# Starting the next batch's first two attention steps inside the tail of the batch before, with scalar evictions and earlier softmax sums

**Profiler page.** How to read it: one execution, slowest core, us unless ns; L and a number is a source line. 1 busy time by engine, 2 the same in 40 slices (tenths; PEclk the granted TensorE clock), 3 DMA queues, 4 the chain that set the end, 5 groups by cost and what they waited for, 6 DMA issues and landing times.

```text
span 3929.1 us, 79077 instructions
## 1 busy us (share of the span) xinstructions
PE 3401.4 (87%) x29449; PEld 2281.7 (58%) x29449; DVE 2842.7 (72%) x6189; ACT 1990.4 (51%) x4561; POOL 985.5 (25%) x1246
## 2 busy tenths in 40 slices
PE   3989889898888989889898988989889898988976
PEld 1556566566556656566565556656566565556654
DVE  5667776777777777776777777777776777777654
ACT  1545455464555546455464555546455464555522
POOL 4050410505023050411505023050411505023010
PEclk8999999999999999999999999999999999999976
DMA  2000000000000000000000000000000000000000
GB/s 66 1 28 2 23 10 15 18 2 28 4 23 10 6 26 2 23 10 15 17 2 28 4 23 9 7 25 2 23 10 15 17 2 28 4 23 7 7 19 3
DMA packets 53318, 57.34 MB, mean 15 GB/s; under 512 B 8848, under 2 KB 35280, under 8 KB 52944
## 3 DMA queue, kind: packets, MB, share of 16 engines
q1 hardware_dynamic: 52944, 52.30, 4.4%
HBM read 47.56 MB, written 4.72 MB: 13 GB/s over the span
## 4 chain that ended last, share of the span: by engine, by line
PE 51%; DVE 30%; issue 10%; ACT 6%; POOL 2%; DVEq 0%; DMA 0%; POOLq 0%; ACTq 0%
PE PS L1030 9%; PE PS L1055 8%; PE PS L1037 8%; DVE NMX L788 4%; PE PS L1192 3%; PE PS L1166 3%; PE PS L1115 3%; DVE WATT L895 2%; ACT ATT L572 2%; PE PS L1080 2%; PE PS L1177 2%; DVE ATT L811 2%; DVE MX L892 2%; DVE ATT L813 2%; PE PS L1230 2%
## 5 line engine op out<-in xcount | busy, mean ns | idle before, releaser
L572 ACT ACTIVATE ATT<-PS,NMX 128x512 f32<-128x512 f32 x1024 | 694.0, 683 | 549.8 <-DVE NMX L788 545.2
L788 DVE TENSOR_REDUCE NMX<-PS 128x1 f32<-128x512 f32 x1024 | 653.0, 679 | 326.4 <-PE PS L1030 325.2
L1037 PEld LDWEIGHTS PS<-ID,ATT 128*128 128x128 f32 x4096 | 449.4, 144 | 495.9 <-issue 444.8
L1037 PE MATMUL PS<-ID,ATT 128*128 128x128 f32 x4096 | 588.0, 285 | 88.8 <-ACT CXT L557 54.4
L1030 PE MATMUL PS<-QKT 64*128 64x512 f32 x2048 | 589.7, 654 | 84.8 <-ACT ATT L572 78.8
L499 POOL COPY GSIL<-REC 128x512 f32<-128x512 f32 x128 | 78.5, 613 | 2122.2 <-DVE REC L785 2122.2
L1055 PE MATMUL PS<-ATT,VE 128*64 128x128 f32 x8192 | 557.8, 278 | 7.5 <-DVE CXT L780 7.5
L1055 PEld LDWEIGHTS PS<-ATT,VE 128*64 128x64 f32 x8192 | 441.9, 138 | 60.7 <-issue 57.1
L648 ACT ACTIVATE WATT<-WATT 128x512 f32<-128x512 f32 x256 | 161.5, 631 | 450.4 <-DVE WATT L895 325.4
L796 DVE COPY ATT<-PS 128x512 f32<-128x512 f32 x512 | 349.3, 682 | 36.6 <-PE PS L1037 35.1
L580 ACT ACTIVATE ATT<-PS 128x512 f32<-128x512 f32 x512 | 303.8, 594 | 0.0
(11 more groups left out here) (190 smaller groups left out, 5680.7 us busy)
## 6 DMA issues: line engine op xcount, KB each, us to landing
X<-in_x SPq DMA_DIRECT2D x32, 256.0 KB, 2.9
X<-weights SPq DMA_DIRECT2D x64, 128.0 KB, 2.9
XN<-weights SPq DMA_DIRECT2D x64, 128.0 KB, 2.9
GSIL<-weights SPq DMA_DIRECT2D x64, 128.0 KB, 2.9
R<-weights SPq DMA_DIRECT2D x64, 128.0 KB, 2.9
out<-X1B SPq DMA_DIRECT2D x16, 256.0 KB, 2.4
WQKV<-in_wqkv SPq DMA_DIRECT2D x1, 768.0 KB, 4.4
WG<-in_wg_t SPq DMA_DIRECT2D x1, 576.0 KB, 5.7
```

What stands on the lines that cost most here:

```text
L572: act.activation(PR[:, u % NP, :], PS[:, plan.bank("scores", u), :], ACT.Exp, bias=NMX[:, u:u + 1], accum_out=SUM[:, u:u + 1]).then_inc(s. ...
L788: dv.tensor_reduce(NMX[:, u:u + 1], PS[:, plan.bank("scores", u), :], AX.X, ALU.max, negate=True).then_inc(s.neg_max, 1)
L1037: last = pe.transpose(PS[:, bank, k * P:(k + 1) * P], PR[:, v % NP, k * P:(k + 1) * P], ID[:, :])
```

**Old kernel.**

| what | value |
|---|---|
| median of three runs | 3929.61 us |
| the profiled execution's own time | 3931.28 us |
| its span, first to last instruction | 3929.1 us |
| mean granted TensorE clock | 0.962 of full speed |
| busy: TensorE, VectorE, ScalarE, GpSimd | 3401.4, 2842.7, 1990.4, 985.5 us |
| DMA engines, mean | 15 GB/s |

**Patch.** Two steps of the next pass (EARLY) are issued inside the tail, after steps 49 and 51, and the next pass's loop then begins at step 2; pieces of layer 1 keep their order and go two to a step in steps 2 to 31 and around the early steps. The transposed probabilities of steps 6 to 21 (evicted in steps 7 to 22) are all copied by ScalarE. The sums' turn and copy move to the end of the step that spreads them. A projection's bank is freed by a new semaphore behind L813.

```diff
 def evac_on_act(u):
-    return u % 2 == 0
+    return u % 2 == 0 or 0 <= u // 2 + LAG_T - (len(EARLY) + LEAD // 2) < PAIRS
+LEAD = 10
-SUMS = {NT * j + NT + 1: j for j in range(H // 2)}
+SUMS = {NT * j + NT: j for j in range(H // 2)}
+EARLY = {FIRST + 16: 0, FIRST + 18: 1}
-        def both(layer0, layer1):
+        def program(layer0, layer1):
+            def halves(part):
+                said = next(part, OVER)
+                yield said
+                if said == MID:
+                    next(part)
+            def moved(part):
+                return None if part is None or next(part, OVER) == OVER else part
+            heads = [layer0(plan) if plan.main or plan.ahead else None for plan in passes]
+            for i, plan in enumerate(passes):
+                head, tail = heads[i], layer1(plan) if plan.second else None
+                n = len(EARLY) if plan.main else 0
+                while head is not None or tail is not None:
+                    step = halves(head) if head is not None else iter(())
+                    if n < STEPS:
+                        tail = moved(tail)
+                        head = None if next(step, OVER) == OVER else head
+                        tail = moved(tail)
+                        next(step, None)
+                    else:
+                        head = None if next(step, OVER) == OVER else head
+                        next(step, None)
+                        tail = moved(tail)
+                    if n in EARLY and plan.ahead:
+                        step = halves(heads[i + 1])
+                        tail = moved(tail)
+                        next(step)
+                        tail = moved(tail)
+                        next(step, None)
+                    n += 1
...
                         yield MID
+                        if plan.main and n in SUMS:
+                            k = SUMS[n]
+                            act.wait_ge(s.sums_psum, past.sums_psum + k + 1)
+                            act.activation(CXT[:, k, :], PS[:, plan.bank("sums", k), :], ACT.Copy)\
+                                .then_inc(s.sums_copied, 1)
...
-                            ch.link(dv.tensor_tensor(T2.rearrange("p h (c d) -> p h c d", c=2),
+                            dv.tensor_tensor(T2.rearrange("p h (c d) -> p h c d", c=2),
...
+                                .then_inc(s.rope_read, 1)
+                            ch.wait()
+                            dv.wait_ge(s.rope_read, past.rope_read + p + 1)
...
                     elif kind == "proj":
-                        pe.wait_ge(s.rope_parts, past.rope_parts + i + 1)
+                        pe.wait_ge(s.rope_read, past.rope_read + i + 1)
...
                             last.then_inc(s.pv_psum, 1)
+                        if plan.main and n in SUMS:
+                            j = SUMS[n]
+                            pe.wait_ge(s.sums_spread, past.sums_spread + j + 1)
+                            bank = take(plan, "sums", j)
+                            for t in range(NT):
+                                last = pe.transpose(PS[:, bank, t * P:(t + 1) * P], RECB[:, t * P:(t + 1) * P], ID[:, :])
+                            last.then_inc(s.sums_psum, 1)
```

More of the change, by code:

```diff
@@ L30 @@
 NW = 8
-PAIRS = NW * QUAD // 2
 FF = 4 * HID
@@ L37 @@
 UNITS = H * NT
+PAIRS = NW * QUAD // 2
 GU = REP * NT
@@ L129, in __init__, with claim @@
         self.uses = uses
[L130 to L148, removed]
+    def claim(self, n):
+        uses = self.uses
+        if self.ahead and n == XTURN:
+            uses.append((self.index, "xn", 0))
+        if self.main and n < STEPS:
+            uses += [(self.index, "scores", 2 * n), (self.index, "scores", 2 * n + 1)]
+        if self.main and 0 <= n - LAG_T < STEPS:
+            uses += [(self.index, "probs", 2 * (n - LAG_T)), (self.index, "probs", 2 * (n - LAG_T) + 1)]
+        if self.main and n in SUMS:
+            uses.append((self.index, "sums", SUMS[n]))
+        if self.main and n == WEIGHTS:
+            uses.append((self.index, "weights", 0))
+        if n in self.turn:
+            uses.append((self.index, "turned", self.turn[n]))
+        if n in self.proj:
+            uses.append((self.index, "proj", self.proj[n]))
+        if self.main and n in MOE:
+            uses += [(self.index, "gate", MOE[n]), (self.index, "up", MOE[n])]
+        if self.ahead and n == LOGIT:
+            uses.append((self.index, "logits", 0))
     def bank(self, kind, i):
@@ L158, in plans @@
     uses, some = [], lambda b: b if 0 <= b < B else None
-    return [Plan(i, past, uses, some(i - 1), some(i), some(i - 2)) for i in range(B + 2)]
-LEAD = 10
+    passes = [Plan(i, past, uses, some(i - 1), some(i), some(i - 2)) for i in range(B + 2)]
+    for i, plan in enumerate(passes):
+        for n in range(len(EARLY) if plan.main else 0, SLOTS_A):
+            plan.claim(n)
+            if n in EARLY and plan.ahead:
+                passes[i + 1].claim(EARLY[n])
+    return passes
 OCOL = QUAD * WIN
@@ L544, in layer1 @@
                     yield
-                for plan in passes:
-                    both(layer0(plan) if plan.main or plan.ahead else None, layer1(plan) if plan.second else None)
+                program(layer0, layer1)
             @block.scalar
@@ L553, in layer0 @@
                     for n in range(SLOTS_A):
[L554 to L558, removed]
                         if plan.ahead and n == XTURN:
@@ L781, in layer0 @@
                                 .then_inc(s.ctxt_ready, 1)
-                        if plan.main and n + 1 in SUMS:
-                            r = PU * SUMS[n + 1]
+                        if plan.main and n in SUMS:
+                            r = PU * SUMS[n]
                             dv.wait_ge(s.exp_done, past.exp_done + r + PU)
@@ L1011, in layer0 @@
                     for n in range(SLOTS_A):
[L1012 to L1018, removed]
                         if plan.ahead and n == XTURN:
```

10 lines of the change are left out of this document (5 added, 5 removed).

**Forecast.** TensorE, busy 87% of the span, was taken as the bound through its waits and slow clock. Terms of -9.3 us a pass, -130.2 for fourteen, made -146.1 with the other passes: 3783 us, 8-in-10 range 3720 to 3867.

**Effect.** The kernel now needs 3.0% less time.

The changed kernel took 3812.32 us (median of four runs, 3809.10 to 3814.54) against 3930.39 for the kernel before: a ratio of 0.9699, 95% interval 0.9688 to 0.9711. The prediction was 3783 us, with a range of 3720 to 3867. The profiled execution took 3814.54 us, its span is 3812.1.

What follows compares the result with a forecast made beforehand.

Steps and rivals of the forecast that it cites:

- A: Last key turn to L1131: would hold steps 1 to 4 in place of 0 to 2; +3.1 us a pass.
- E: Rest of the tail after the expert steps: step 0's scores and a longer wait for quantising add 2.4 us a pass.
- B: Most of the attention steps: the wait for the sums' copy nearly goes; -3.0 us a pass.
- C: End of the attention, from the second gate product: shrinks from 15.3 to 4.9 us; -10.4 us a pass.
- D: Nine steps with projections and experts, bound by VectorE: quantise segments leave, gate products come in; -1.4 us a pass.
- Pass 16 and the first two: Passes outside the fourteen full ones: -7.9 us for pass 16, -8 us for passes 0 and 1 together.
- the second: Rival: shorter new waits each cost a slow stretch, +6 us a pass, 3867 us; chance 0.12.
- slow scores after L1255: Sign in the tail that the rival of slow stretches behind new waits holds; no size given.
- The first: Rival: the projection and expert steps are a latency chain, -3.9 us more a pass, 3728 us; chance 0.14.
- the third: Rival: ScalarE becomes the bound in the sixteen pair steps, 13.1 us for fifteen passes, 3980 us; chance 0.07.
- the wait of L1255: Sign of being right, in the tail behind quantising: this wait would be 1 to 2 us.
- The own range: Whole kernel: times from 3735 to 3840 us counted as the forecast itself, chance 0.64.

Runs made afterwards that it cites:

- e6: Kernel before with the sums' turn and copy moved, plus the new semaphore and wait on VectorE, bank release as before: 3890.07 us, 0.9899.
- e10: Kernel before with the earlier bank release alone, including the new semaphore and wait: 3960.14 us, 1.0075.
- e12: Changed kernel, bank release as before, first early step's scores sooner, one more piece behind step 32, new semaphore removed: 3724.43 us, 0.9478.
- e1: Changed kernel with a projection's bank let go behind the sum, as before: 3794.30 us, 0.9652.
- e2: Changed kernel with transposed probabilities copied as before, even ones by ScalarE, odd ones by VectorE: 3815.27 us, 0.9712.
- e8: Changed kernel with the bank let go as before and the first early step's scores issued ahead of the turn of FH: 3772.62 us, 0.9600.
- e5: Kernel before with the earlier bank release alone, but by mistake GpSimd's spread one step later: 4028.82 us, 1.0253.
- e3: Changed kernel with sums turned and copied at the start of steps 4j+5 as before, GpSimd's spread one step later by mistake: 3923.85 us, 0.9987.
- e9: Changed kernel with sums turned and copied at the start of steps 4j+5, GpSimd's spread where it was before: 3910.05 us, 0.9952.

**Why the prediction was right, and where it was not.**

The direction and the mechanism were right: the end of the attention and its begin close up when two steps are moved out of them, and the sums' wait goes. The time came out 29 us above the forecast: the sum was 1.7 us a pass too good in the mean (2.3 in the pass shown), 23 us in fourteen, and 6 us too good at the two ends. That it came so near owes something to errors of both signs. By its steps, in the pass shown:

- **A and E.** I had step 1 in A; both early steps are issued ahead of the last key turn, so they lie in E, and the two must be read together: +5.5 forecast, -1.3 + 11.6 = +10.3 measured. This is the step that failed. The wait for FH was put at 1.6 us and is 3.29, and I gave E no slow clock at all. In the row of the timeline the turns lose 1.3 us to it, the scores 0.95 and L1289 0.6 (against 2.91 us of the same product in the kernel before); with the 1.7 us of wait that is 4.5 of the 4.8 that were missed. I had seen that quantising would end four steps later, but counted one segment for it; what stands ahead of the turn is all sixteen projections' rotary work in place of thirteen. VectorE is busy there for 53.87 us of 58.25 (45.29 of 49.09 before).
- **B.** Forecast and measured agree at about -3, but by two errors. The sums alone bring 4.6 us where I had 3.0 (the waits in the list are 3.4; the rest is not settled), the evictions 1.0 to 1.2 where I had 0, and step 32's work is in B now, +2.6, where I had counted it in C. So C is 2.31 us and not 4.9. Of the two waits behind L942 that I counted in C, one ends where C begins and lay in B; that it is gone pays for the longer wait of the turn of XL (0.95 to 1.94 us), which I had not seen. B and C together: -13.4 forecast, -15.9 measured.
- **D.** -1.4, as forecast, though VectorE is busy for 30.97 us where I had 30.2, and idle for less. The 0.5 us that I gave to the second wait on VectorE was too little: it costs 2 us a pass over D and E (e6, e10 and e12), and I had given nothing for it in E. That the release itself would only let TensorE run ahead is what e1 and e10 show; that beside the early steps it brings the lower clock with it in E I had not seen.
- **Pass 16 and the first two.** The spans differ by 117.0 us, 107.0 of them between the first and the fifteenth start of layer 1's queries (L1131, L1159); 10.0 are left, 15.9 were forecast. The first of these starts comes 3.1 us later than before (290.86 against 287.73), though I had taken 8 us off the first two passes and added 3.1 for the A behind them; in e1_bank it comes at 287.24, so the bank's release costs time there too. Behind the fifteenth 13.1 us are gone.

Of the rivals, the second (slow stretches behind the new waits) is partly what happened, and its sign, slow scores after L1255, is in the timeline: its place was the tail, not the waits in A, where the clock is 1.00. The first is refuted by e1 and e10, the third by e2. Of the signs of being right one failed, the wait of L1255 (1 to 2 us forecast, 3.29 measured). The own range of 3735 to 3840 held the result.

**What to carry to other kernels.**

Where one engine sets a stretch, count every instruction added to it, a bare wait among them: here one more wait for each of sixteen blocks took back some 31 of the estimated 70 us that the sums' move could bring. When work is moved into a tail, ask what now stands ahead of the tail's last dependent step on the engine that feeds it, and have independent work of the bound engine ready at that place. Read two neighbouring stretches together when the edit moves instructions over the border, and take a part out on its own before it is called harmless: the bank's release cost 18 us beside the others.

**What the hardware showed that I had not expected.**

- A separate wait instruction on VectorE between two of its operations shows as 0.075 us more of idle time ((28.1 - 8.9) / 256).
- VectorE's instructions can be longer beside GpSimd's. In the kernel before, the sum of 128x320 takes 0.49 us in all sixteen places where GpSimd does nothing, and 0.49 to 1.17 us in the 240 where it works; the scaling of 128x704 takes 0.53 us alone and up to 1.48 beside it. Which of GpSimd's instructions do it was not separated.
- A wait of 3.3 us of TensorE was followed by stretches at the lower of its two clock levels, in which the same twelve turns took 2.82 us and not 1.53; in e1_bank a wait of 3.0 us at the same place was followed by turns at 1.53 in seven of fourteen passes and by 1.65 to 2.82 in the others, and in e8 one of 1.93 us by 2.82 in two of fourteen. The length of the wait alone does not tell them apart, and these runs do not say what does.
- GpSimd's copy of 0.61 us, issued one step later in its stream, cost 69 us in one order of steps (e5 against e10) and 14 in another (e3 against e9).
